# Units of two batches, 64 queries by 64 keys, in every attention stage, with the remaining text queries of eight batches in units of their own

## The chip, the cores and the metric

The kernel runs on one NeuronCore of a Trainium2 chip (trn2). The metric is the device time of one execution in microseconds. Engines are named as the profile names them: PE is TensorE, DVE VectorE, ACT ScalarE, POOL GpSimd, SP SyncE.

## The reference

Sixteen images become 64 tokens each, sixteen texts of 77 tokens pass through four transformer layers, and the 141 tokens per batch then pass one attention with a semi-local mask and one mixture of 16 experts (top 3) with a shared expert. All is float32.

```python
# four text layers; D = 128, 8 heads of 16, 16 batches of 77 tokens
h = layer_norm(x, ln1_g[l], ln1_b[l])
q, k, v = (h @ Wq[l] + bq[l]), (h @ Wk[l] + bk[l]), (h @ Wv[l] + bv[l])
scores = where(causal | pad, -inf, q k^T * scale)
x = x + softmax(scores) v @ Wo[l] + bo[l]
x = x + gelu(layer_norm(x, ...) @ W1[l] + b1[l]) @ W2[l] + b2[l]
# joint attention over 64 image + 77 text tokens (i query, j key, n = 141)
mask = (((i + j >= n - 64) & (i + j <= n)) | ((j <= 64) & (j <= n - i))) & (j <= i)
h = h + (silu(attention) * u) @ w_out.T + b_out
# experts: sigmoid affinities, top 3 of 16 by affinity + bias, normalised gates
h = h + shared_expert(norm(h)) + sum_k gate_k * expert_k(norm(h))
```

With this mask an image query sees only image keys, and a text query sees keys 0 to 70 at most; from the 13th text query on (i of 77 and more) it sees no key beyond 64.

## The kernel before

Tokens lie in 18 tiles of 128: tiles 0 to 7 hold the image tokens, 8 to 17 the text tokens (16 times 77, packed). Four engines run programs of their own that are tied by semaphores; the order in each is written out by hand. The four text layers are one loop. A pass of it has three stretches: norms and the projections to qT, kT and the values (`QK_ORDER`), attention, and the feed-forward part (`FFN_ORDER`). A joint attention over all tokens follows, then the experts: 102 steps (6 chunks of 384 tokens, 17 experts each).

Attention runs in units. PE's loop `attend_pe` does in iteration i: the scores of unit i (with the keys spread by head in `k_exp`, so that one matmul gives four heads, and a bfloat16 matmul that adds the mask), the flip of unit i-1 (transposes of the probabilities into PSUM banks 4 and 5), the mix of unit i-2 (probabilities times values, bank 6), and the transposing back of the context of unit i-3 (bank 7). `attend_dve` takes the row maximum of the scores, subtracts it (`neg_max`, `probs`), and divides the context by its denominator; `attend_act` evicts the flip (`probsT`) and takes the exponential; POOL's `spread_keys` fills `k_exp`. Other work is hung beside iterations: `TXT_SPARE`, `TOK_STEPS` and `ALL_SPARE` name the iterations in which PE projects something into the free columns of bank 6.

A text unit is one batch: 77 queries by 77 keys, 8 heads, 16 units a layer. In the joint attention a pair of batches is three units, `text[0]`, a `PairUnit` and `text[1]`; the `PairUnit` computes the image queries of both batches, one on PSUM partitions 0 to 63 and the other on 64 to 127, with the values of two heads set block by block into `v_pair`.

```python
QK_ORDER = [("T", 0), ("QK", 0), ("T", 1), ("V", 0), ("QK", 1), ("T", 2), ("V", 1), ("QK", 2), ("V", 2)]
units += [text[0], PairUnit(pair, keys, [v_pair[:, b] for b in pair], ident_bf[:], pair_mask[:], 0), text[1]]
for stage in range(8):
    routing(0, stage)      # DVE, 13 tiles, all of it ahead of the first expert step
```

The output groups after the joint attention (`OUT_GROUPS`, six of them) are normed, turned and routed in two parts: the first four groups early, the last two late. Part 0 of the routing (13 tiles) stands ahead of the expert steps, part 1 (5 tiles) beside steps 1 to 8; the shared expert is the last of the 17. A matmul of float32 is two records of MATMUL in the trace.

## Time and profile before

| | |
|---|---|
| median of 3 runs | 704.43 us (704.38 to 705.04) |
| profiled execution | 705.76 us, span 703.9 us, mean granted clock 0.964 |
| PE | busy 643.8 us, 91% of the span |
| DVE | busy 470.0 us, 67% |
| POOL, ACT | 331.7 us (47%), 323.0 us (46%) |
| chain that ended last | PE 79%, DVE 11%, POOL 5%, issue 3% |

Busy times overlap, so the shares do not add up to one. The chain is the part to read first: it follows the end of the kernel back to what released each step.

### The profile page before, as it was taken

Reading aid. Unit: us, or ns where it says so; the run is one execution under the profiler, and the core shown is the slowest. Engines: PE = TensorE matmul, PEld = TensorE weight load, DVE = VectorE, ACT = ScalarE, POOL = GpSimd, SP = SyncE. Lnnn points to the kernel's source line nnn. Section 1 sums busy time; section 2 is a strip of 40 time slices with the busy share of each in tenths; the row PEclk is TensorE's granted clock in tenths of the full one; section 3 lists DMA queues with packets and bytes.
Section 4 is the critical chain, followed back from the end, with each engine's and each line's share of the span. In section 5 each row is a group of like instructions: output and inputs, shape, how many; then the busy total and the mean of one; then the engine's idle time right before and its main releaser. Section 6 shows DMA issues by size and latency. Waiting matters only on the chain.

```text
span 703.9 us, 14154 instructions
## 1 busy us (share of the span) xinstructions
PE 643.8 (91%) x4848; PEld 537.0 (76%) x4848; DVE 470.0 (67%) x1218; ACT 323.0 (46%) x586; POOL 331.7 (47%) x358
## 2 busy tenths in 40 slices
PE   0489999999999999999996989998779999999997
PEld 0268877788777887678874458887769999999996
DVE  3856767667666676766768346688876666666664
ACT  2124463344633445435462245664455555555553
POOL 6643325533335333353245065555535555555554
PEclk9979999999999999999999899998589999999999
DMA  8000001000010000100001001110000000000000
GB/s 268 16 13 1 2 5 42 11 0 0 4 41 11 0 0 4 41 0 0 0 0 45 1 0 47 47 46 12 1 0 2 13 2 11 0 11 11 1 13 12
DMA packets 11982, 12.95 MB, mean 18 GB/s; under 512 B 2489, under 2 KB 9993, under 8 KB 11818
## 3 DMA queue, kind: packets, MB, share of 16 engines
q1 hardware_dynamic: 10186, 10.46, 5.1%
q10 hardware_dynamic: 1440, 1.40, 0.6%
q0 software_dynamic: 320, 0.63, 0.3%
q8 instruction: 19, 0.31, 0.2%
q14 instruction: 17, 0.14, 0.1%
HBM read 11.31 MB, written 1.18 MB: 18 GB/s over the span
## 4 chain that ended last, share of the span: by engine, by line
PE 79%; DVE 11%; POOL 5%; issue 3%; ACT 1%; DMA 1%; POOLq 0%; DVEq 0%; SPq 0%; ACTq 0%
PE ps L460 12%; PE ps L419 11%; PE ps L1214 8%; PE ps L1216 7%; PE ps L1215 7%; PE ps L443 7%; PE ps L1110 4%; DVE x_norm L602 3%; PE ps L421 3%; PE ps L1241 2%; PE ps L1079 2%; POOL rstd L611 2%; PE ps L630 2%; POOL x_tok L699 2%; PE ps L1016 1%
## 5 line engine op out<-in xcount | busy, mean ns | idle before, releaser
L574 POOL TENSOR_TENSOR k_exp<-kT,const 128x616 f32<-128x616 f32 (+1 forms) x96 | 99.0, 1040 | 138.7 <-PE ps L421 92.1
L819 POOL TENSOR_TENSOR hg_lo<-qT,hg_hi 128x384 fp32r<-128x384 f32 x102 | 104.1, 1021 | 82.8 <-ACT hg_hi L989 82.8
L419 PE MATMUL ps<-k_exp,qT 128*77 128x308 f32 (+1 forms) x320 | 106.1, 419 | 0.9 <-DVE v_pair L1516 0.9
L544 DVE TENSOR_REDUCE neg_max<-ps 77x8 f32<-77x616 f32 (+2 forms) x88 | 68.3, 776 | 55.2 <-PE ps L421 51.0
L526 ACT ACTIVATE probsT<-ps 77x616 f32<-77x616 f32 (+2 forms) x88 | 59.1, 672 | 98.4 <-PE ps L443 89.7
L1621 DVE TENSOR_TENSOR qT<-qT,ps 128x384 f32<-128x384 f32 x102 | 56.5, 554 | 53.3 <-ACT qT L980 44.9
L980 ACT ACTIVATE qT<-ps 128x384 f32<-128x384 f32 x102 | 50.2, 492 | 84.3 <-PE ps L1216 84.3
L531 ACT ACTIVATE probs<-probs 77x616 f32<-77x616 f32 (+2 forms) x88 | 61.7, 701 | 48.4 <-DVE probs L551 47.9
L460 PE MATMUL ps<-v_txt,probsT 77*77 77x68 f32 (+3 forms) x1024 | 78.3, 229 | 0.3
L460 PEld LDWEIGHTS ps<-v_txt,probsT 77*77 77x77 f32 x1024 | 76.6, 149 | 1.1 <-DVE ctx_sb_t L564 1.1
L551 DVE TENSOR_TENSOR probs<-ps,neg_max 77x616 f32<-77x616 f32 (+2 forms) x88 | 68.4, 777 | 3.0
L1214 PE MATMUL ps<-h_hi,w_lo 128*128 (+1 forms) x204 | 69.7, 341 | 0.0
L1216 PE MATMUL ps<-h_lo,w_hi 128*128 (+1 forms) x204 | 68.8, 337 | 0.0
L1215 PE MATMUL ps<-h_hi,w_hi 128*128 (+1 forms) x204 | 68.8, 337 | 0.0
L443 PEld LDWEIGHTS ps<-const,probs 77*77 77x77 f32 (+1 forms) x640 | 54.4, 147 | 15.4 <-issue 5.7
L1631 DVE TENSOR_TENSOR qT<-qT,ps 128x384 f32<-128x384 f32 x96 | 53.3, 555 | 13.0 <-PE ps L1241 3.6
L602 DVE TENSOR_SCALAR x_norm<-x_tok,mv,rstd 128x128 f32<-128x128 f32 x118 | 46.6, 499 | 21.7 <-POOL rstd L611 21.7
L443 PE MATMUL ps<-const,probs 77*77 77x77 f32 (+1 forms) x640 | 57.5, 233 | 3.4 <-ACT probs L531 2.8
L617 PE MATMUL ps<-const,x_norm 128*128 128x128 f32 x120 | 23.1, 314 | 33.5 <-DVE x_norm L602 32.4
L989 ACT ACTIVATE hg_hi<-qT 128x384 fp32r<-128x384 f32 x102 | 52.7, 516 | 0.8 <-DVE wait_carrier L1625 0.4
L419 PEld LDWEIGHTS ps<-k_exp,qT 128*77 128x77 f32 x320 | 42.8, 155 | 13.4 <-issue 1.7
L609 POOL TENSOR_TENSOR veps<-mv,eps_t 128x3 f32<-128x3 f32 (+2 forms) x36 | 7.3, 204 | 90.3 <-DVE mv L595 90.3
(182 smaller groups left out, 1285.5 us busy)
## 6 DMA issues: line engine op xcount, KB each, us to landing
w_stage<-in_w_exp SPq DMA_DIRECT2D x17, 192.0 KB, 2.4
w_t<-in_w SPq DMA_DIRECT2D x8, 256.0 KB, 2.7
out_tokens<-x_tok SPq DMA_DIRECT2D x6, 192.0 KB, 2.1
patches<-in_patches SPq DMA_DIRECT2D x1, 1024.0 KB, 11.4
w_qkv_t<-in_w_qkv SPq DMA_DIRECT2D x4, 192.0 KB, 2.3
row<-in_row SPq DMA_DIRECT2D x4, 192.0 KB, 3.5
x_norm<-in_pos SPq DMA_DIRECT2D x1, 576.0 KB, 9.4
jrow<-in_jrow ACTq DMA_DIRECT2D x1, 328.0 KB, 7.4
```

The costliest lines, as they stand in the source:

```text
L419: nc.tensor.matmul(dst, qT[:, u.qcol:u.qcol + u.nq], u.kslot[:, 4 * half:4 * half + 4, 0:u.nk], start=True, stop=False, skip_group_check=True)
L443: last = nc.tensor.transpose(ps[0:u.nk, 4 + h // 4, (h % 4) * u.nq:(h % 4 + 1) * u.nq], probs[0:u.nq, j % 2, h // 4, (h % 4) * u.nk:(h % 4 ...
L460: last = nc.tensor.matmul(ps[0:u.nq, 6, lo * VW:(h + 1) * VW], probsT[0:u.nk, j % 2, h // 4, (h % 4) * u.nq:(h % 4 + 1) * u.nq], u.vals[0: ...
L531: nc.scalar.activation(probs[0:u.nq, i % 2, :, 0:4 * u.nk], probs[0:u.nq, i % 2, :, 0:4 * u.nk], ACT.Exp).then_inc(probs_sb, 1)
L544: nc.vector.tensor_reduce(neg_max[0:u.nq, i % 2, :].rearrange("p (a h) -> p a h", a=2), scores_at(i, u).rearrange("p a (h k) -> p a h k", ...
L551: nc.vector.tensor_tensor(probs[0:u.nq, i % 2, :, 0:4 * u.nk].rearrange("p a (h k) -> p a h k", h=4), scores_at(i, u).rearrange("p a (h k) ...
L574: last = nc.gpsimd.tensor_tensor(dst[:, :, at:at + n], kT[:, col:col + n].unsqueeze(1).broadcast_to([P, NH, n]), head_mask.unsqueeze(2).br ...
L602: last = nc.vector.tensor_scalar(x_norm[:, t, :], x_tok[:, t, :], mv[:, t, 0:1], rstd[:, t:t + 1], ALU.subtract, ALU.mult)
L819: nc.gpsimd.tensor_tensor(hg_lo[:, r % 2, :], hg_t[:, r % 2, :], hg_hi[:, r % 2, :].bitcast(F32), ALU.subtract).then_inc(hglo_sb, 1)
L1214: nc.tensor.matmul(dst, w_lo[:, e, w * D:(w + 1) * D], x_hi, start=start, stop=False)
L1215: nc.tensor.matmul(dst, w_hi[:, e, w * D:(w + 1) * D], x_hi, start=False, stop=False)
L1216: return nc.tensor.matmul(dst, w_hi[:, e, w * D:(w + 1) * D], x_lo, start=False, stop=stop)
```

## The change

All attention runs in units of two batches now, 64 queries by 64 keys each: in a text layer 8 such units (queries 0 to 63 of each text, whose keys are 0 to 63 by causality), in the joint attention 16 (8 of the image queries, 8 of the last 64 text queries). What is left of the text queries, 13 a batch in a layer and 14 in the joint attention, is done for eight batches at once by a `TailUnit`, two in each attention: its queries are spread by head (`q_exp`, on POOL) and its keys are not. The context of a tail comes out transposed, with head pairs on 32 partitions each, and DVE writes it straight into `ctxT`. A text layer needs the values of the odd heads on partitions 64 to 127 for that (`odd_values`, 16 more matmuls of 64 columns, and two more evictions on DVE), and ACT copies those of the even heads (`even_values`). Around this: the steps of the side work are renumbered for the shorter loops, the memsets of `v_joint` and `gateT` on POOL are gone from the start (that of `gateT` moves into the joint attention), the bias over all tiles (5.08 us on POOL) becomes four pieces on DVE, only three output groups are early (`OUT_EARLY`), the routing has three parts (4, 6 and 8 tiles) with the last two beside expert steps 1 to 14, and the shared expert comes first in a chunk, so that step 0 needs no gates. `HEAD` goes from 13 to 20, which moves steps between the unrolled start and the end of the loop.

```diff
-OUT_EARLY = 4
+OUT_EARLY = 3
+ROUTE_GROUPS = [(0, 1), (1, OUT_EARLY), (OUT_EARLY, NO)]
+ROUTE_STEPS = {**{r: [(1, r - 1)] for r in range(1, 9)}, 9: [(2, 0)], 10: [(2, 1)], 11: [(2, 2), (2, 3)], 12: [(2, 4)],
+               13: [(2, 5), (2, 6)], 14: [(2, 7)]}
-TXT_SPARE = {11: (8, 2, 2), 12: (10, 2, 2)}
+TXT_SPARE = {9: (8, 2, 2), 10: (10, 2, 2)}
-TOK_STEPS = {3: 0, 4: 1}
+TOK_STEPS = {7: 0, 8: 1}
+BIAS_STEPS = {6: (0, 5), 8: (5, 5), 10: (10, 4), 12: (14, 4)}
+TXT_UNITS = [("main", 0), ("main", 1), ("tail", 0), ("main", 2), ("tail", 1)] + [("main", p) for p in range(3, B // 2)]
+JOINT_UNITS = [u for p in range(B // 2) for u in
+               [("main", p), ("image", p)] + ([("tail", p)] if p < 2 else [])]
...
+        def tail_scores(i, u):
+            for half in range(2):
+                dst = ps[0:u.rows, 2 * (i % 2) + half, 0:4 * u.nk]
+                nc.tensor.matmul(dst, u.mask_l, u.mask_rs[half], start=True, stop=False, skip_group_check=True)
+                for k in range(4):
+                    n = 4 * half + k
+                    last = nc.tensor.matmul(dst[:, k * u.nk:(k + 1) * u.nk],
+                                            q_exp[:, u.no, n * u.rows:(n + 1) * u.rows], u.keys(u.batches[n]),
+                                            start=False, stop=(k == 3), skip_group_check=True)
...
+        def tail_mix(j, u):
+            for n in range(TAIL_BATCHES):
+                for c in range(NH // 2):
+                    at = (n % 4) * u.rows + 2 * c * u.n
+                    nc.tensor.matmul(ps[c * 2 * HD:(c + 1) * 2 * HD, 6, n * 2 * u.n:(n + 1) * 2 * u.n],
+                                     v_all[0:u.nk, u.batches[n], c * 2 * HD:(c + 1) * 2 * HD],
+                                     probsT[0:u.nk, j % 2, n // 4, at:at + 2 * u.n], start=True, stop=True)
...
+            for side in range(2):
+                for c in range(NH // 2):
+                    h = 2 * c + side
+                    last = nc.tensor.matmul(ps[c * 2 * HD:(c + 1) * 2 * HD, 6, den:den + TAIL_BATCHES * u.n],
+                                            side_ones[side][0:u.nk], by_batch[:, :, :, h * u.n:(h + 1) * u.n],
+                                            start=(side == 0), stop=(side == 1), skip_group_check=True)
...
+        def tail_context(dve, j, u, at):
...
+            nc.vector.reciprocal(tail_rec[:, 0:m], ps[:, 6, 2 * m:3 * m])
+            nc.vector.tensor_scalar(even, both[:, :, 0, :], even_head, None, ALU.mult).then_inc(tail_part, 1)
...
-            nc.gpsimd.memset(v_joint[:], 1.0).then_inc(s_zero, 1)
             nc.gpsimd.memset(v_pair[:], 0.0).then_inc(s_zero, 1)
-            nc.gpsimd.memset(gateT[:].bitcast(F32), 0.0).then_inc(s_zero, 1)
...
+                    if b >= 4:
+                        pool.wait_ge(scores_psum, l * N_TXT + TXT_UNITS.index(("main", (b - 4) // 2)) + 1)
+                    spread_keys(b, T0 + b * S_TXT)
+                    if b in (3, 5):
+                        pool.wait_ge(q_sb, l * NG + NG)
+                        spread_queries((b - 3) // 2, TXT_TAIL, MAIN)
...
-                    if i == 13:
+                    if i == 10:
                         norm_moments(dve, TXT_GROUPS[0], second_norm(1))
-                    if i == 15:
+                    if i == N_TXT + 1:
                         norm_apply(dve, TXT_GROUPS[0], second_norm(1))
...
+            act.wait_ge(k_sb, LAYERS * NG + NA)
+            nc.scalar.activation(k_joint[:, :, 0:S_IMG], kT[:, 0:T0].rearrange("p (b k) -> p b k", b=B), ACT.Copy)
+            nc.scalar.activation(k_joint[:, :, S_IMG:], kT[:, T0:T0 + TXT_TOKENS].rearrange("p (b k) -> p b k", b=B)
+                                 [:, :, 0:K_JOINT - S_IMG], ACT.Copy).then_inc(kjoint_sb, 1)
...
+                e = (e - 1) % (E + 1)
```

PE, in the middle of a text layer's attention, before: one whole unit (scores and mask, flip, mix of the unit before it, context turned back).

```order
L419 MATMUL ps<-k_exp,qT 77x308
L421 MATMUL ps<-txt_mask,mask_l_bf 77x308
L419 MATMUL ps<-k_exp,qT 77x308
L421 MATMUL ps<-txt_mask,mask_l_bf 77x308
L443 MATMUL ps<-const,probs 77x77 x8
L460 MATMUL ps<-v_txt,probsT 77x68 x5
L460 MATMUL ps<-v_txt,probsT 77x51
L460 MATMUL ps<-v_txt,probsT 77x34
L460 MATMUL ps<-v_txt,probsT 77x17
L515 MATMUL ps<-const,ctx_sb_t 128x77
```

PE in the same place now, iteration 4 of a text layer: the scores of the second tail (L490, L493), the flip of a main unit (L502), the mix of the first tail (L530 and its denominators L538), and after it the scores of a main unit (L475, L481).

```order
L490 MATMUL ps<-txt_mask,tail_l_txt 104x308
L493 MATMUL ps<-kT,q_exp 104x77 x4
L490 MATMUL ps<-txt_mask,tail_l_txt 104x308
L493 MATMUL ps<-kT,q_exp 104x77 x4
L558 REGISTER_ALU
L502 MATMUL ps<-const,probs 128x128 x4
L530 MATMUL ps<-probsT,v_all 32x26 x32
L538 MATMUL ps<-probsT,const 32x104 x8
L580 MATMUL ps<-const,ctx_sb_t 128x128
L551 REGISTER_ALU
L475 MATMUL ps<-k_exp,qT 64x256 x4
L481 MATMUL ps<-txt_mask,mask_l_bf 64x256 x4
```

A main unit is 4 matmuls of scores, 4 of masks, 4 turns and 8 mixes where two text units had 4, 4, 16 and 16; a tail is 10, 8 and 40.

DVE at the end of a text layer's attention, now: the contexts of the last two main units (r_den, ctx_sb_t), between them the residual add of tiles 10 and 11 (L1571), the moments of the first output group (L688), and behind them its norm (L695).

```order
L648 RECIPROCAL r_den<-ps 128x8
L649 REGISTER_ALU
L652 TENSOR_TENSOR ctx_sb_t<-ps,r_den 128x128
L1571 TENSOR_TENSOR x_tok<-x_tok,ps 128x256
L1465 REGISTER_ALU
L678 BN_STATS stats<-x_tok 128x6 x2
L685 REGISTER_ALU
L686 MEMSET wait_carrier 1x1
L688 BN_AGGR mv<-stats 128x2 x4
L648 RECIPROCAL r_den<-ps 128x8
L649 REGISTER_ALU
L652 TENSOR_TENSOR ctx_sb_t<-ps,r_den 128x128
```

Before, the moments stood in iteration 13 and the norm in iteration 15 of a loop that ended with iteration 18; now they stand in iterations 10 and 11 of one that ends with iteration 12.

## Rows read from the trace of the kernel before

**Rows 1.** The page: engine busy times, and the chain that ended last.

```profile
PE 643.8 (91%) x4848; PEld 537.0 (76%) x4848; DVE 470.0 (67%) x1218; ACT 323.0 (46%) x586; POOL 331.7 (47%) x358
...
PE 79%; DVE 11%; POOL 5%; issue 3%; ACT 1%; DMA 1%; POOLq 0%; DVEq 0%; SPq 0%; ACTq 0%
```

**Rows 2.** Timeline of PE, one text unit of layer 1: start us, us.

```profile
149.85 0.68 PE L419 MATMUL ps<-k_exp,qT 128*77 128x308 f32 x2
...
151.71 1.22 PE L460 MATMUL ps<-v_txt,probsT 77*77 77x68 f32 x16
...
152.88 0.68 PE L419 MATMUL ps<-k_exp,qT 128*77 128x308 f32 x2
```

**Rows 3.** Timeline of the joint attention, a pair unit and its neighbours.

```profile
440.84 1.08 PE L430 MATMUL ps<-k_exp,qT 128*64 128x256 f32 x8
...
442.08 0.70 PE L443 MATMUL ps<-const,probs 77*71 77x77 f32 x8
442.29 0.69 DVE L544 TENSOR_REDUCE neg_max<-ps 128x8 f32<-128x512 f32 x1 [0.72 <-PE ps L435]
...
443.74 0.63 ACT L531 ACTIVATE probs<-probs 128x512 f32<-128x512 f32 x1 [0.24 <-DVE probs L551]
...
445.04 0.60 PE L453 MATMUL ps<-const,probs 128*128 128x128 f32 x4
...
445.48 1.22 PE L460 MATMUL ps<-v_joint,probsT 71*77 71x68 f32 x16
...
448.48 0.67 PE L472 MATMUL ps<-v_pair,probsT 128*64 128x68 f32 x16
...
449.08 0.28 PE L515 MATMUL ps<-const,ctx_sb_t 77*128 77x77 f32 x1
```

**Rows 4.** Group by line and form: busy us, mean ns, idle before.

```profile
L574 POOL TENSOR_TENSOR k_exp<-kT,const 128x512 f32<-128x512 f32 x16 | 16.8, 1047 | 19.9 <-ACT kT L908 19.9
```

**Rows 5.** Timeline of PE, values of the odd heads.

```profile
397.51 0.68 PE L1135 MATMUL ps<-jw,hT 128*64 128x64 f32 x8
```

**Rows 6.** Timeline: ends of layer 1's attention, and a root on POOL.

```profile
127.88 0.74 PE L419 MATMUL ps<-k_exp,qT 128*77 128x308 f32 x2
...
173.36 1.02 POOL L611 TENSOR_TENSOR rstd<-veps,half_t 128x4 f32<-128x4 f32 x1
...
176.45 0.72 PE L443 MATMUL ps<-const,probs 77*77 77x77 f32 x8
...
178.70 1.10 DVE L602 TENSOR_SCALAR x_norm<-x_tok,mv,rstd 128x128 f32<-128x128 f32 x4
...
182.65 1.10 PE L1079 MATMUL ps<-hT,w_t 128*128 128x512 f32 x2
```

**Rows 7.** Windows of 1 us, PE: busy share, granted clock (0.50 is 1.2 GHz).

```profile
33.00:34.00 1.00, 0.00 (x0) 0.50 0.00 0
...
43.00:44.00 1.00, 1.00 (x6) 1.00 0.00 0
...
500.00:501.00 1.00, 1.00 (x7) 0.50 0.03 8
```

**Rows 8.** Timeline of the start: a memset on POOL, norms on DVE.

```profile
24.19 6.26 DVE L602 TENSOR_SCALAR x_norm<-x_tok,mv,rstd 128x128 f32<-128x128 f32 x3 [0.51 <-POOL rstd L611]
...
27.88 2.02 POOL L711 MEMSET gateT<- 128x2304 f32 x1
```

**Rows 9.** Timeline of the joint attention's ends and of the routing.

```profile
413.82 0.68 PE L419 MATMUL ps<-k_exp,qT 128*77 128x284 f32 x2 [0.94 <-DVE v_pair L1516]
...
480.78 0.60 PE L453 MATMUL ps<-const,probs 128*128 128x128 f32 x4
...
498.51 5.57 PE L1185 MATMUL ps<-w_gate,hT 128*128 128x16 f32 x26
...
504.96 0.36 DVE L1579 TENSOR_TENSOR kT<-kT,jrow 128x208 f32<-128x208 f32 x1
...
513.92 2.32 PE L1206 MATMUL ps<-const,gates 128*32 128x128 f32 x10 [2.92 <-DVE gates L1607]
```

More of the change, by code:

```diff
@@ L182, in __call__, with keys, context, tails @@
     def __call__(self, k):
+        return self.l * N_TXT + k
+    def keys(self, k):
         return self.l * B + k
+    def context(self, k):
+        return self.l * (B // 2) + k
+    def tails(self, k):
+        return self.l * 2 + k
     def group(self, g):
@@ new lines, in joint_units @@
+        def joint_units():
+            units, rows = [], PAD_ROW + 1
+            for kind, p in JOINT_UNITS:
+                if kind == "tail":
+                    units.append(TailUnit(
+                        p, JOINT_TAIL, 0, K_JOINT, lambda b: k_joint[:, b, :], tail_l_joint[0:S_TXT, :],
+                        [joint_mask[0:S_TXT, :].unsqueeze(1).broadcast_to([S_TXT, 4, K_JOINT])] * 2))
+                    continue
+                image = kind == "image"
+                mask = (ident_bf[0:rows, 0:MAIN], (image_mask if image else main_mask)[0:rows, :])
+                units.append(pair_unit(
+                    p, [b * S_IMG if image else T0 + b * S_TXT + S_TXT - MAIN for b in (2 * p, 2 * p + 1)],
+                    [mask, mask], 2 * p + image, image * P))
@@ L532, in attend_act @@
                                          ACT.Exp).then_inc(probs_sb, 1)
-                if 0 <= i - 3 < n and (i - 3) % group_size == group_size - 1:
-                    act.wait_ge(c_psum, at(i - 2))
-                    evict_ctx((i - 3) // group_size)
+                if 0 <= i - 3 < n and not units[i - 3].tail and units[i - 3].ctx_no % 2 == 1:
+                    no = units[i - 3].ctx_no
+                    act.wait_ge(c_psum, at.context(no + 1))
+                    evict_ctx(no // 2)
                 beside(i)
+        def tail_context(dve, j, u, at):
+            m = TAIL_BATCHES * u.n
+            both = ps[:, 6, 0:2 * m].rearrange("p (b s q) -> p b s q", b=TAIL_BATCHES, s=2)
+            even, total = (t[:, 0:m].rearrange("p (b q) -> p b q", b=TAIL_BATCHES) for t in (tail_even, tail_sum))
+            dve.wait_ge(o_psum, at(j + 1))
+            nc.vector.reciprocal(tail_rec[:, 0:m], ps[:, 6, 2 * m:3 * m])
+            nc.vector.tensor_scalar(even, both[:, :, 0, :], even_head, None, ALU.mult).then_inc(tail_part, 1)
+            dve.wait_ge(tail_part, at.tails(u.no + 1))
+            nc.vector.scalar_tensor_tensor(total, both[:, :, 1, :], odd_head, even, ALU.mult, ALU.add
+                                           ).then_inc(tail_mid, 1)
+            dve.wait_ge(tail_mid, at.tails(u.no + 1))
+            first = T0 + u.batches[0] * S_TXT
+            dst = ctxT[:, first:first + TAIL_BATCHES * S_TXT].rearrange("p (b q) -> p b q", b=TAIL_BATCHES)
+            nc.vector.tensor_tensor(dst[:, :, u.at:u.at + u.n], total,
+                                    tail_rec[:, 0:m].rearrange("p (b q) -> p b q", b=TAIL_BATCHES), ALU.mult
+                                    ).then_inc(ctx_sb, 1)
         def attend_dve(dve, units, at, beside):
             n = len(units)
+            pairs = 0
             for i in range(n + 2):
@@ L1019, in values, with odd_values @@
                     last.then_inc(v_psum, 1)
+                def odd_values(m):
+                    if m == 1:
+                        pe.wait_ge(v_sb, l * 4 + 1)
+                    for b in range(8 * m, 8 * m + 8):
+                        col, at = T0 + b * S_TXT, (b % 8) * (D // 2)
+                        last = nc.tensor.matmul(
+                            ps[MAIN:P, ODD_BANKS[m], at:at + D // 2], hT[:, col:col + MAIN],
+                            w_qkv_t[:, 2 * D:3 * D].rearrange("p (c s w) -> p c s w", s=2, w=HD)[:, :, 1, :],
+                            start=True, stop=True)
+                    last.then_inc(vodd_psum, 1)
                 for what, g in QK_ORDER:
@@ L1569, in _ @@
                 norm_moments(dve, group, out_base + g + 1)
-            for g in (4, 5):
+            for g in range(OUT_EARLY, NO):
                 norm_apply(dve, OUT_GROUPS[g], out_base + g + 1)
```

607 lines of the change are left out of this document (332 added, 275 removed).

## The prediction

> **What bounds the kernel now.** I read the page first, then the chain, then the timelines of the stretches that the change touches. The page shows PE busy for 91% of the span, and the chain that ended last lies on PE for 79% of it [rows 1]. In the middle of a text layer one unit follows the next every 152.88 - 149.85 = 3.03 us with no idle row on PE [rows 2]: there a microsecond less of PE's work is a microsecond less of time, until another engine or the way through them takes over. Three kinds of stretches are otherwise: the end of each text attention, the path from the joint attention to the first expert step, and the start, where PE waits for DVE and POOL.
>
> **The unit that replaces two.** The trace already has a unit of two batches, 64 by 64. Its scores with mask take PE from 440.84 to 442.08, 1.24 us; its flip from 445.04 to 445.48, 0.44; its mix from 448.48 to 449.08, 0.60 [rows 3]. The turning back of a context adds 0.1 to 0.2 (152.88 - 151.71 = 1.17 for 16 records of mix and one such turn, against which 16 records are about 1.05). A main unit now has four mask matmuls of 64 columns for two of 128; they lie pairwise on different halves of the partitions, as the scores do, so I add 0.05 and bound it by 0.2. That is **2.46 us** (2.4 to 2.6) in place of 6.07.
>
> Is PE still the limit at 2.46? The way from the end of one unit's scores to its flip is 442.08 to 443.74 + 0.63 = 444.37, so 2.3 us with a wait [rows 3], and all other PE work of an iteration lies in between: it just fits. DVE needs 0.69 twice, about 0.5 for the context: 2.0. POOL spreads keys for two batches, 2 x 1.05 = 2.1 [rows 4]. All three lie under 2.46, but by 0.1 to 0.4 only; side work on DVE will show.
>
> **The tail units**, which no row shows. Scores: 16 records with 104 stationary columns. 77 stationary columns go at 67 to 73 ns a record (1.17 / 16) [rows 2]; scaled by columns that is 90 to 95, plus two masks: 1.7 us. Flip: eight turns of 104 columns, between 0.11 each for 128 (0.44 / 4) and less: 0.7. Mix: 64 records of 26 columns on four column strips, and 16 records of 104 columns for the denominators. The nearest rows are the pair mix, 0.60 / 16 = 37 ns a record on two strips in turn, and the odd values, 0.68 / 8 = 85 ns a record on one strip [rows 5]. I take 37, since here too strips alternate: 2.4 + 0.6 = 3.0 us. Upper end 85 for all of them: 6.8 us. Lower end, four strips at twice the pair's rate: 1.6 + 0.4. So a tail is **5.4 us**, from 4.4 to 9.2; there are ten of them. On DVE its context is four operations on 104 columns. The nearest price is 0.69 for 512 elements [rows 3], which bounds them at 2.8, under the 4.9 us that PE needs for that iteration.
>
> The Trainium skill (TensorEngine Tiling, Instruction Overhead) says that every matmul costs some 60 cycles however few columns it has. By that page the 64 records of 26 columns would take 64 x 25 ns = 1.6 us at full clock, an estimate that would put the tails 0.8 us lower each; the pair mix at 37 ns for 68 columns doesn't contradict it, and no row here has so few columns on a strip.
>
> **A text layer.** Laid out step by step, with the same side work as before (values 3, two tokenizer projections, one residual projection), the way from the first scores to the last is 8 x 2.46 + 2 x 5.4, less the last flip and mixes, plus side work and 0.4 for a first wait on keys: 31.0 us, where it was 176.45 - 127.88 = 48.6 [rows 6]. **-17.6.** PE gets 32 more records of odd values, 0.68 for 8 with the end of the last one in it, 32 x 76 to 85 ns: **+2.4**; POOL's second spread of keys hides behind them. Their evictions on DVE (2 x 0.7) fall into its idle time; if they didn't, another 1.4.
>
> The end of the attention gets worse. Before, the last scores were done at 176.45 and the first hidden matmul stood at 182.65, 6.2 us later, with no norm in the way [rows 6]. Now the norm's inputs are complete only in iteration 10 of 12: after mix 8 come on DVE a context, the add and statistics (1.4), moments (0.5), on POOL the root (0.2 + 1.02 [rows 6]), on DVE the norm (1.1), on PE four turns (0.5), on ACT the eviction (0.8). That chain starts 4.1 us after the last scores and ends 10.0 after: **+3.8**. In these six microseconds PE has some 2.5 us of work. At 33 us, when PE waited for norms, the granted clock was 0.50 (1.2 GHz), and at 43, after PE had taken work again, it was 1.00 [rows 7]. I expect such a drop here, four times. How long it lasts no row fixes; between nothing and the 9 us from 34 to 43 I take 4.6 at half clock, of which half is lost: **+2.3** (0 to 4.5). Sum of a layer: -17.6 + 2.4 + 3.8 + 2.3 = -9.1, four times **-36.5**.
>
> **The start.** Three norms took DVE 6.26 us from 24.19 while POOL ran three memsets, the last (2.02 us) ending at 29.90 [rows 8]; four of them took 1.10 at the end of an attention [rows 6]. Two of the memsets are gone, so the norms should end 3.5 earlier. The odd values of layer 0 run at the low clock and give 0.5 back: **-3**.
>
> **The joint attention.** From its first scores (413.82) to its last (480.78) it is 67.0 us [rows 9]. Now 16 x 2.46 + 2 x 5.6 = 50.6 with the side work, and the last six iterations have 3 to 4 us of DVE work each (joins, gates, statistics), so +2. Before it, ACT copies keys into `k_joint`, which PE waits for: +1.3. The bias pieces on DVE (3 us in all) use up DVE's slack. Behind it, eight tiles are late instead of five, +1.7. **-11.4.** Routing: part 0 took from 504.96 to 513.92, 9.0 us, for 13 tiles [rows 9], and PE waited at its end. For 4 tiles I take 4.5, and PE has two expert steps to do meanwhile: -3.5. The other 14 tiles are routed beside steps 1 to 14, where DVE has some 0.6 us a step free: +1.5. **-2.**
>
> **Sum:** -36.5 - 3 - 11.4 - 2 = -52.9, and +3 for waits of iterations in which side work meets the narrow margin of 0.1 us: about -50. From the profiled execution's own 705.8 us that is 655.8; the median is 1.3 below the profiled one, so **654**.
>
> **The rivals.** *Slow tails.* At 85 ns a record a tail is 9.2 us, ten of them +38: 692. For it: the one-strip row. Against it: strips alternate. *The clock falls in the tails.* At 500 us PE counts as busy 1.00 and the clock stays at 0.50, while 26 records of 16 columns run, 5.57 us long [rows 7, 9]. Narrow matmuls do not lift it, and ten tails with 26 columns on a quarter of the array might let it fall; +2.3 each: 677. Against it: a tail's mix is only 3 us between wide matmuls. *It goes better.* The ends keep their clock (-9) or the tails take 4.4 (-10): 635 to 644. *Slower than before.* The clock is at 1.2 GHz through the attention stretches, because they have too much waiting and too many narrow matmuls. PE work there is 4 x 31 + 50 = 174 us, which would double: 828. It decides from the point where 50 of the 174 us, 29%, are at half clock. Against it: the present pair units run at full clock. The Trainium skill (TensorEngine Tiling, Key Properties) says that a change of tiling mode drains the engine; every main unit changes four times between 64 and 128 columns. The pair unit's rows hold that cost already, so it stays out of the sum. *It does nothing*: excluded where PE has no idle row and its work shrinks by a third.
>
> **How the numbers follow.** Forecast 0.53 (641 to 668); slow tails 0.13; clock in the tails 0.15; better 0.14; slower than before 0.03; unforeseen waits that leave 695 to 703, 0.02. The range of 8 in 10 reaches into both neighbours: 636 to 684. Faster by over 0.2% (about what a measurement of this kernel can tell) 0.96, within 0.01, slower 0.03.
>
> **What would show it.** In the profile after: main units 2.4 to 2.6 us apart; a tail's mix near 3.0; a wait of PE for the norm (x_norm) at the end of each text attention, and a clock of 0.50 behind it; three norms at the start in under 3.5 us; gates ready before PE asks. I am wrong if POOL's key spreading or the way over DVE and ACT sets the distance of the units (2.8 or more), which would add 0.4 x 48 = 19 us, or if the tails cost what the first rival says.

## The result, and the profile after

The changed kernel takes **633.12 us** (median of 4 runs, 632.25 to 633.52), the kernel before 704.73 in the runs beside it: ratio 0.898, 95% interval 0.8965 to 0.8996. The forecast was 654, with a range of 636 to 684; the measured time lies 3 us below the range, on the side of the rival called *it goes better*, whose 635 to 644 it passes by 2 us. Below, differences between kernels are given through their ratios to the kernel before, times 705 us, since the chips differ by 0.2%; an interval of plus or minus 0.2% is 1.4 us.

The page of the changed kernel, the lines that answer to [rows 1]:

```profile
span 630.2 us, 13978 instructions
...
PE 553.0 (88%) x4892; PEld 450.2 (71%) x4892; DVE 417.6 (66%) x1143; ACT 283.2 (45%) x545; POOL 325.6 (52%) x350
...
PE 67%; DVE 11%; issue 9%; POOL 8%; ACT 3%; POOLq 0%; DMA 0%; SPq 0%; DVEq 0%; ACTq 0%
```

PE has 91 us less to do, and the span is 73.7 us shorter; the rest went into waits. PE's share of the chain fell from 79% to 67%, while "issue", time in which an engine waits for nothing that the profile shows, rose from 3% to 9%.

Timeline of PE, the first tail unit of layer 1 and its neighbours (start us, us; L490 and L493 scores, L530 and L538 mix, L475 the next unit's scores):

```profile
115.48 0.30 PE L490 MATMUL ps<-txt_mask,tail_l_txt 97*104 97x308 bf16 x1
...
117.17 0.60 PE L502 MATMUL ps<-const,probs 128*128 128x128 f32 x4
...
119.81 0.94 PE L508 MATMUL ps<-const,probs 104*77 104x104 f32 x8 [0.32 <-ACT probs L596]
120.68 0.67 PE L519 MATMUL ps<-v_pair,probsT 128*64 128x68 f32 x16
...
123.66 0.72 PE L530 MATMUL ps<-probsT,v_all 77*32 77x26 f32 x62
...
124.23 0.54 PE L538 MATMUL ps<-probsT,const 77*32 77x104 f32 x14
124.71 0.33 PE L580 MATMUL ps<-const,ctx_sb_t 128*128 128x128 f32 x1
```

Scores 117.17 - 115.48 = 1.69 (forecast 1.7), flip 120.68 - 119.81 = 0.87 (0.7). The mix is the surprise: 124.71 - 123.66 = **1.05 us in place of 3.0**; its 64 narrow records take 0.54, some 9 ns each.

Timeline of PE, first and last scores of layer 1's attention and the way to the hidden layer, as [rows 6]:

```profile
110.86 1.08 PE L475 MATMUL ps<-k_exp,qT 128*64 128x256 f32 x8
...
138.70 0.66 PE L502 MATMUL ps<-const,probs 128*128 128x128 f32 x4
...
147.10 1.11 PE L710 MATMUL ps<-const,x_norm 128*128 128x128 f32 x4 [2.16 <-DVE x_norm L695]
...
149.08 2.08 PE L1210 MATMUL ps<-hT,w_t 128*128 128x512 f32 x2 [0.66 <-ACT hT L967]
```

From the first scores to the last it is 138.70 - 110.86 = 27.8 us (48.6 before), from there to the first hidden matmul 10.4 (6.2 before). That pair of hidden matmuls takes 2.08 where it took 1.10 [rows 6]: PE's clock has fallen. Windows of both kernels over 9 us around the first hidden matmul (the last three numbers: granted clock, DMA share, GB/s), first of the kernel after, then of the kernel before:

```profile
143.00:152.00 9.00, 5.78 (x31) 3.51 (x32) 5.36 (x26) 1.71 (x4) 2.26 (x4) 0.71 0.00 0
```

```profile
182.00:191.00 9.00, 8.63 (x43) 5.13 (x42) 6.14 (x26) 7.13 (x12) 2.94 (x6) 1.00 0.03 7
```

The start, timeline of DVE and PE, as [rows 8]:

```profile
24.44 2.45 DVE L695 TENSOR_SCALAR x_norm<-x_tok,mv,rstd 128x128 f32<-128x128 f32 x3 [0.51 <-POOL rstd L704]
...
32.46 1.10 PE L1127 MATMUL ps<-w_qkv_t,hT 128*77 128x128 f32 x8 [2.96 <-DVE qT L1545]
...
37.92 1.08 PE L475 MATMUL ps<-k_exp,qT 128*64 128x256 f32 x8
```

The joint attention, timeline of PE, as [rows 9]:

```profile
355.69 1.08 PE L475 MATMUL ps<-k_exp,qT 128*64 128x256 f32 x8 [1.96 <-ACT k_joint L1029]
...
405.16 0.66 PE L502 MATMUL ps<-const,probs 128*128 128x128 f32 x4
...
415.88 1.12 PE L710 MATMUL ps<-const,x_norm 128*128 128x128 f32 x4 [2.98 <-DVE x_norm L695]
...
432.08 3.59 PE L1314 MATMUL ps<-w_gate,hT 128*128 128x16 f32 x16 [0.58 <-ACT hT L965]
435.51 0.67 PE L1344 MATMUL ps<-h_hi,w_lo 128*128 128x384 f32 x1
...
441.18 0.44 PE L1372 MATMUL ps<-gateT,select 128*128 128x384 f32 x1 [0.68 <-ACT gateT L1084]
```

With the first scores of each attention as marks, the two spans compare as follows.

| stretch | before | after | difference |
|---|---|---|---|
| start to first scores | 42.68 | 37.92 | -4.8 |
| three layers, first scores to first scores | 256.30 | 218.14 | -38.2 |
| fourth layer and joint projections | 114.84 | 99.63 | -15.2 |
| joint attention, first scores to last | 66.96 | 49.47 | -17.5 |
| last scores to first expert step | 27.95 | 30.35 | +2.4 |
| expert steps to the end | 195.2 | 194.7 | -0.5 |
| span | 703.9 | 630.2 | -73.7 |

The pair that was profiled lies apart by 2 us more than the medians do (705.76 and 632.25 for 704.73 and 633.12), so 73.7 stands for a difference of 71.6.

### The profile page after: what moved, and what is told of

It reads as the page before. It is cut to its first block, busy times and chain, and to the rows that moved or that the text cites. A ratio compares the mean times of both kernels' runs of the same rounds, so it can differ in the third digit from the quotient of the medians.

```text
span 630.2 us, 13978 instructions
## 1 busy us (share of the span) xinstructions
PE 553.0 (88%) x4892; PEld 450.2 (71%) x4892; DVE 417.6 (66%) x1143; ACT 283.2 (45%) x545; POOL 325.6 (52%) x350
## 4 chain that ended last, share of the span: by engine, by line
PE 67%; DVE 11%; issue 9%; POOL 8%; ACT 3%; POOLq 0%; DMA 0%; SPq 0%; DVEq 0%; ACTq 0%
PE ps L1344 8%; PE ps L1346 8%; PE ps L1345 8%; PE ps L1241 6%; PE ps L1210 5%; PE ps L475 5%; PE ps L502 3%; PE ps L519 3%; POOL k_exp L659 3%; PE ps L1372 2%; PE ps L493 2%; DVE x_norm L695 2%; POOL rstd L704 2%; PE ps L710 2%; PE ps L723 2%
## 5 line engine op out<-in xcount | busy, mean ns | idle before, releaser
L659 POOL TENSOR_TENSOR k_exp<-kT,const 128x512 f32<-128x512 f32 x80 | 83.8, 1066 | 73.4 <-ACT kT L978 29.2
L591 ACT ACTIVATE probsT<-ps 128x512 f32<-128x512 f32 (+2 forms) x58 | 37.4, 645 | 59.3 <-PE ps L502 49.1
L1774 DVE TENSOR_TENSOR qT<-qT,ps 128x384 f32<-128x384 f32 x96 | 53.2, 555 | 10.4 <-PE ps L1372 1.3
L629 DVE TENSOR_REDUCE neg_max<-ps 128x8 f32<-128x512 f32 (+2 forms) x58 | 40.9, 705 | 25.1 <-PE ps L481 12.1
L475 PE MATMUL ps<-k_exp,qT 128*64 128x256 f32 x384 | 51.7, 390 | 4.8 <-POOL k_exp L659 2.8
L695 DVE TENSOR_SCALAR x_norm<-x_tok,mv,rstd 128x128 f32<-128x128 f32 x118 | 39.6, 408 | 22.9 <-POOL rstd L704 22.9
L596 ACT ACTIVATE probs<-probs 128x512 f32<-128x512 f32 (+2 forms) x58 | 37.2, 641 | 28.1 <-DVE probs L636 28.1
L1210 PE MATMUL ps<-hT,w_t 128*128 128x384 f32 (+1 forms) x96 | 45.1, 603 | 2.9 <-ACT hT L967 2.9
L636 DVE TENSOR_TENSOR probs<-ps,neg_max 128x512 f32<-128x512 f32 (+2 forms) x58 | 41.1, 708 | 2.0
L1344 PEld LDWEIGHTS ps<-h_hi,w_lo 128*128 128x128 f32 x204 | 38.9, 191 | 0.2
L1345 PEld LDWEIGHTS ps<-h_hi,w_hi 128*128 128x128 f32 x204 | 38.9, 191 | 0.0
L1346 PEld LDWEIGHTS ps<-h_lo,w_hi 128*128 128x128 f32 x204 | 38.8, 190 | 0.0
```

Source lines behind the costliest of these rows:

```text
L475: nc.tensor.matmul(ps[k * MAIN:(k + 1) * MAIN, 2 * (i % 2) + half, 0:4 * MAIN], qT[:, u.qcols[k]:u.qcols[k] + MAIN], u.kslots[k][:, 4 * ha ...
L659: nc.gpsimd.tensor_tensor(kview(b), kT[:, col:col + MAIN].unsqueeze(1).broadcast_to([P, NH, MAIN]), head_mask.unsqueeze(2).broadcast_to([P ...
L695: last = nc.vector.tensor_scalar(x_norm[:, t, :], x_tok[:, t, :], mv[:, t, 0:1], rstd[:, t:t + 1], ALU.subtract, ALU.mult)
L1210: nc.tensor.matmul(ps[:, HIDDEN_BANKS[j % 5], 0:nt * P], w_1_t[:, f * D:(f + 1) * D], hT[:, t0 * P:(t0 + nt) * P], start=True, stop=True). ...
L1344: nc.tensor.matmul(dst, w_lo[:, e, w * D:(w + 1) * D], x_hi, start=start, stop=False)
L1345: nc.tensor.matmul(dst, w_hi[:, e, w * D:(w + 1) * D], x_hi, start=False, stop=False)
```

## The experiments

Each kernel differs from the changed kernel by the edit shown.

**1 and 2. Is the tail's mix cheap, and why?** The first doubles its narrow matmuls:

```diff
-            for n in range(TAIL_BATCHES):
+            for n in [*range(TAIL_BATCHES), *range(TAIL_BATCHES)]:
                 for c in range(NH // 2):
```

> The 32 narrow matmuls of every tail's mix (64 records) are issued twice, ten tails; the result stays the same. Theory (a record costs about 9 ns, as the changed kernel's trace has it: 64 in 0.54 us, and PE sets the length of a tail's iteration): 0.55 us more a tail, +5.5 us, 638.5. Rival 1 (the forecast's price of 37 ns a record is right in general, and the trace's row is flattered by overlap with something that a second set would lose): +2.4 a tail, +24, 657. Rival 2 (a tail's iteration is set by DVE, ACT or POOL, and its mix is hidden): within 1 us of 633.

Measured: 651.11 us (median of 4), ratio 0.9236 (0.9211 to 0.9262), so **+18.0**. No theory had that. Timeline of PE in this kernel, layer 0's first tail, and then two rows of its waits (us in total, times, longest us):

```profile
51.98 1.25 PE L530 MATMUL ps<-probsT,v_all 77*32 77x26 f32 x124
54.34 0.22 PE L530 MATMUL ps<-probsT,v_all 77*32 77x26 f32 x2 [1.10 <-issue]
```

```profile
PE ps L530 <- issue: 6.5, 6, 1.6
PE ps L1158 <- issue: 5.5, 3, 2.0
```

124 records run within 1.25 us, still at 9 to 10 ns, and then PE stands still for 1.10 us with nothing to wait for in the program. The changed kernel has neither of these two rows in its waits.

From the first narrow record of a mix to the context turned back behind it, the ten mixes take 24.1 us in all where they took 10.6: of these 13.5 us, 6.5 are waits named issue, in six of the ten, and 320 more matmuls at 17 ns are 5.5. The three waits at the top of a layer (L1158) add little, though they are 5.5 us long: they stand in place of waits for x_norm and qT, and from the last scores of a layer to the next layer's first it is 45.2, 45.0 and 45.5 us for 45.6, 45.8 and 44.8. Most of the rest is the clock: 1.6 us behind the wait of 1.37 us in layer 3 (granted clock 0.72 from 281 to 287 us), as much at the joint attention's start, and 1.3 at the start of the kernel. So the execution price in the theory held, and a second price came up: that of getting instructions to PE.

The profile has a trace of that. These are its DMA rows for the 16 KB packets of a queue named instruction (packets, MB, share), first in the changed kernel, then in the kernel of the third experiment below, then in this one:

```profile
q8 instruction: 19, 0.31, 0.2%
```

```profile
q8 instruction: 20, 0.33, 0.2%
```

```profile
q8 instruction: 48, 0.79, 0.5%
```

Between 94 and 260 us, in layers 1 and 2, the first two kernels have no such packet and this one has 21, nine in a pass of the loop: so in each pass instructions are brought in again. The reading that the longer loop no longer fits where they are held wasn't tested by itself. Ahead of each of the nine waits such a packet was under way or had landed at most 1.2 us before. So this kernel doesn't test the length of a burst alone; it also makes the loop longer, and that falls on the top of a layer too.

The second kernel exchanges the two loops, so that eight matmuls in a row go to one strip of 32 columns:

```diff
-            for n in range(TAIL_BATCHES):
-                for c in range(NH // 2):
+            for c in range(NH // 2):
+                for n in range(TAIL_BATCHES):
```

> The loops of a tail's mix are exchanged: all eight batches on one strip of 32 columns, then the next strip. The same 32 matmuls of 26 columns, nothing more. Theory (the low price comes from four strips that work at the same time when successive records alternate): the 64 records take 1.4 to 2.4 us in place of 0.54, +0.9 to +1.8 a tail, +9 to +18, so 642 to 651. Rival (a record of 26 columns is simply short, whatever strip the one before was on): 0.54 us again, 633 within 1.

Measured: 644.84 us (median of 4), ratio 0.9147 (0.9132 to 0.9161), **+11.7**, and in the timeline of PE:

```profile
50.46 1.81 PE L530 MATMUL ps<-probsT,v_all 77*32 77x26 f32 x61
...
127.07 0.33 PE L580 MATMUL ps<-const,ctx_sb_t 128*128 128x128 f32 x1
```

The row of layer 1's tail begins at 124.86, so the mix is 127.07 - 124.86 = 2.21 in place of 1.05; +1.16, ten times, is the +11.7. Same matmuls, same sizes, another order: 64 records cost 1.7 us on one strip after the other and 0.54 in turn over four. The rival (short because narrow) is out. Each of these matmuls has values of its own to load as well; whether it is the matmuls or their loads that overlap on different strips, this run doesn't tell. A repetition of half the narrow matmuls tells how far the burst goes:

```diff
-            for n in range(TAIL_BATCHES):
+            for n in [*range(TAIL_BATCHES), *range(TAIL_BATCHES // 2)]:
```

> Half of the narrow matmuls of a tail's mix are issued a second time: 96 records in place of 64 (128 in the run that doubled them, which cost 18 us, with waits named issue of 1.1 us in the first tail's mix of each layer and of up to 2.0 at the top of a layer). Theory (a burst runs at 9 ns a record as long as instructions stand ready, and what cost 18 us is the supply of instructions running dry): the extra 32 records cost their 0.28 us a tail, +3, with no or few issue waits, 636; at most +6. Rival (every extra record costs the same 28 ns, and the 0.54 us was never the whole price): +9, 642.

Measured: 636.79 us (median of 5), ratio 0.9034 (0.9019 to 0.9050), **+3.7**. Timeline of PE, layer 0's two tails:

```profile
50.43 0.99 PE L530 MATMUL ps<-probsT,v_all 77*32 77x26 f32 x94
...
56.42 0.89 PE L530 MATMUL ps<-probsT,v_all 77*32 77x26 f32 x81
58.00 0.29 PE L530 MATMUL ps<-probsT,v_all 77*32 77x26 f32 x12 [0.69 <-issue]
```

One such wait in ten tails; 2.8 us of execution and 0.7 of waiting make the 3.7. The time is as the theory had it. The one wait stands in layer 0, with a packet of instructions landed 0.7 us before it; in layers 1 and 2, where none is brought in, no burst of 96 has a wait. Of the bursts of 128, four have none either. So what goes with the waits is that instructions are being brought in while a burst uses them up; how long a loop, or a burst, may be without it, these runs don't fix.

**3. The start.** Two memsets of idle buffers come back to POOL:

```diff
+            nc.gpsimd.memset(k_exp[:], 0.0).then_inc(s_zero, 1)
             nc.gpsimd.memset(v_pair[:], 0.0).then_inc(s_zero, 1)
+            nc.gpsimd.memset(q_exp[:], 0.0).then_inc(s_zero, 1)
```

> POOL sets two idle buffers (128x2048 and 128x1792, 14% fewer elements than the two that the change took away from the start) in the same place as before, beside DVE's first norms. Theory (the start gained 4.8 us: the norms by 3.8 and the rest by PE's clock, which did not fall in the shorter wait): the three norms take 5.5 to 6.3 us again, QK work at the start is at half clock, +4 to +5 us, 637 to 638. Rival 1 (only the norms' own delay counts): +2.5 to +3, 636. Rival 2 (the start is set by something else, gathers or weights): within 1 us.

Measured: 638.17 us (median of 5), ratio 0.9048 (0.9024 to 0.9072), **+4.7**. Timelines of DVE, PE and POOL:

```profile
24.37 5.72 DVE L695 TENSOR_SCALAR x_norm<-x_tok,mv,rstd 128x128 f32<-128x128 f32 x3 [0.51 <-POOL rstd L704]
```

```profile
24.35 1.81 POOL L802 MEMSET k_exp<- 128x2048 f32 x1
26.09 1.91 POOL L803 MEMSET v_pair<- 128x2176 f32 x1
```

```profile
35.66 1.99 PE L1129 MATMUL ps<-w_qkv_t,hT 128*77 128x128 f32 x8 [4.96 <-DVE qT L1547]
...
42.69 1.08 PE L475 MATMUL ps<-k_exp,qT 128*64 128x256 f32 x8
```

A third memset, of `q_exp`, runs from 27.95 to 29.54. The norms take 5.72 in place of 2.45 and end some 0.6 us behind the last memset: three norms, at other places 0.34 us each, were held by POOL's memsets. PE then waits 4.96 in place of 2.96, and after that the same eight matmuls take 1.99 in place of 1.10, at half clock. First scores at 42.69, 4.8 later.

The half of the theory on the norms is shown. The other half, that the shorter wait keeps the clock, holds for some executions only. The kernel of experiment 4 has the start of the changed kernel, and in its trace:

```profile
32.46 1.99 PE L1127 MATMUL ps<-w_qkv_t,hT 128*77 128x128 f32 x8 [3.49 <-DVE qT L1551]
```

Among the twelve profiled kernels that have this start, the changed one with them, five take 17.7 us from the first turn of x_norm to the first scores, at full clock, and seven 19.1 to 19.3, with matmuls at half clock behind a wait of 3.1 to 3.6 us; with the memsets back it is 22.5. So the memsets cost 3.3 us with the clock down in both, and another 1.5 against an execution that kept it, as the changed kernel's profiled one did. Whether an execution gets that 1.5 is luck: the program up to there is the same.

**4. What the clock costs at the end of a text attention.** PE works through its waits:

```diff
+                def fill(n):
+                    for _ in range(n):
+                        nc.tensor.transpose(ps[:, 5, 0:P], ident, ident)
                 def hidden_first(i):
                     if i == N_TXT + 1:
+                        fill(16)
                         norm_transpose(pe, TXT_GROUPS[0], norm_no(l, NG + 1), T2_BANKS[0])
                     if i == N_TXT + 2:
                         pe.wait_ge(s_w1, l * 16 + 16)
+                        fill(6)
                         hidden(0, 0)
```

> At each text attention's end PE turns the identity into a bank that nobody reads: 16 times ahead of its wait for the normed tokens (idle for 2.16 us there) and 6 times ahead of the first hidden matmul. Theory (in a layer about 2 us are lost to the half clock behind those waits, and the clock falls because PE idles): granted clock 1.00 through the stretch, the first pair of hidden matmuls 1.0 us in place of 2.08, -1.5 to -2 a layer, 625 to 627. Rival 1 (what costs is the wait of 10 us for the chain itself, not the clock): within 1 us of 633. Rival 2 (the filling itself delays the turns): 633 to 637.

Measured: 627.58 us (median of 5), ratio 0.8891 (0.8870 to 0.8911), **-6.3**, 1.6 a layer. Timeline of PE and the window over the same stretch:

```profile
143.78 1.97 PE L1215 MATMUL ps<-const 128*128 128x128 f32 x16
146.01 0.66 PE L710 MATMUL ps<-const,x_norm 128*128 128x128 f32 x4 [0.27 <-DVE x_norm L695]
...
147.54 1.13 PE L1210 MATMUL ps<-hT,w_t 128*128 128x512 f32 x2
```

```profile
143.00:152.00 9.00, 8.63 (x64) 6.02 (x62) 5.86 (x31) 3.94 (x6) 2.26 (x4) 1.00 0.02 7
```

Nothing reads what is turned. Clock 1.00 where it was 0.71, the first hidden pair 1.13 in place of 2.08. The wait for the normed tokens ends when it did before; only the speed behind it differs. So the clock's share of that end is measured by itself: 1.6 us a layer by the time. The traces say rather more: from a layer's first scores to the next layer's it is 70.4 us three times, for 72.9, 73.1 and 72.1, so 2.3 a layer; in this profiled execution the clock was down at the kernel's start (its row in experiment 3), which took 1.4 back.

**5. The wait itself.** The norm of the first group one iteration earlier:

```diff
-TXT_SPARE = {9: (8, 2, 2), 10: (10, 2, 2)}
+TXT_SPARE = {6: (8, 2, 1), 9: (10, 2, 2)}
...
-                        take_stats((t0, nt), l * ADDS + (k + 1), i == 10)
+                        take_stats((t0, nt), l * ADDS + (k + 1), i == 9)
-                    if i == 10:
+                    if i == 9:
                         norm_moments(dve, TXT_GROUPS[0], second_norm(1))
-                    if i == N_TXT + 1:
+                    if i == 10:
                         norm_apply(dve, TXT_GROUPS[0], second_norm(1))
+                    if i == N_TXT + 1:
```

> In the text attention tiles 8 and 9 get their residual projection in iteration 6 in place of 9, tiles 10 and 11 in 9 in place of 10; the first group's moments are then formed in iteration 9 and its norm in iteration 10 of 12, one iteration earlier each. Theory (the way norm, four turns, eviction sets the first hidden matmul; the trace has PE waiting 2.16 us for x_norm there): the wait for x_norm gone or under 0.3 us, first hidden matmul 2 us sooner after the last scores, and with a shorter wait the half clock shorter as well, -2 to -3.5 a layer, 619 to 625. Rival 1 (what ends there last is PE's own work and the last context, which have another 1.5 us to go): -0.5 to -1 a layer, 629 to 631. Rival 2 (an earlier projection takes the place of something in the dense iterations): within 1 us of 633.

Measured: 619.35 us (median of 5), ratio 0.8780 (0.8764 to 0.8796), -14.2. In this kernel tiles 8 and 9 of the residual stream take wrong values, because in iteration 6 the second tail's mix and the projection share columns of bank 6. The next kernel has `5: (8, 2, 1)` in its place:

> As the run with the norm one iteration earlier, but the projection of tiles 8 and 9 stands in iteration 5. In iteration 6 its columns of bank 6 were those that the second tail's mix also fills, so that run's residual stream took wrong values from there, with the same instructions; here the columns are free. Theory (the time does not hang on the values): 619 to 620 again. Rival (iteration 5 is a worse place, for PE or DVE): 621 to 624.

Measured: 618.80 us (median of 5), ratio 0.8767 (0.8745 to 0.8788), **-15.1**, 3.8 a layer. Timeline of PE and its window:

```profile
135.15 0.66 PE L502 MATMUL ps<-const,probs 128*128 128x128 f32 x4
...
141.28 0.66 PE L710 MATMUL ps<-const,x_norm 128*128 128x128 f32 x4 [0.37 <-DVE x_norm L695]
...
142.81 1.13 PE L1210 MATMUL ps<-hT,w_t 128*128 128x512 f32 x2 [0.76 <-ACT hT L967]
```

```profile
139.00:150.00 11.00, 9.28 (x53) 5.58 (x54) 7.08 (x31) 6.85 (x12) 3.11 (x5) 1.00 0.02 6
```

The wait is down from 2.16 to 0.37 us, the way from the last scores to the hidden layer from 10.4 to 7.7, and with the short wait the clock stays at 1.00. I had given it up to 3.5 a layer. By the traces a layer is 68.6 us for 72.1 to 73.1: the way is 2.7 shorter, the attention ahead of it 0.5 longer (28.3 for 27.8), and the rest, some 2 us, is about the clock's share of experiment 4.

**6. The joint attention's two ends.** The wait for the copied keys moves to where they are used:

```diff
                         pe.wait_ge(qexp_sb, at.tails(u.no + 1))
+                        if isinstance(at.l, int):
+                            pe.wait_ge(kjoint_sb, 1)
...
-            pe.wait_ge(kjoint_sb, 1)
```

> PE no longer waits for the copied keys (k_joint) ahead of the joint attention's first scores, but ahead of the first tail's, two units later. Theory (PE's 1.96 us of idle time there is due to ACT's two copies alone; before the change it was 0.94 for v_pair): first scores 1.0 us sooner and, if ACT's copies then don't hold up its first probsT and exp, the whole of it is kept: -1 to -1.5. Rival (ACT is in the copies when the first unit's turn comes and passes the delay on): within 0.5 us of 633.

Measured: 632.90 us (median of 5), ratio 0.8966 (0.8954 to 0.8978): -1.1, with an interval that overlaps that of the changed kernel, so by time alone it is open. In its timeline PE's wait ahead of the first joint scores is 0.83 us, for `k_exp` and no longer for the copies, in place of 1.96, and the next wait (for ACT's exp) is 1.09 in both: the profile bears out the theory's -1.1.

At the other end the last contexts are turned back before the norm, and DVE's gate and norm go ahead of its joins:

```diff
-                after(i)
+                if not isinstance(at.l, int):
+                    after(i)
                 if 0 <= i - 3 < n and not units[i - 3].tail:
...
+                if isinstance(at.l, int):
+                    after(i)
...
             def joint_beside(i):
+                if i == 18:
+                    gate_context(2)
+                if i == 19:
+                    norm_apply(dve, OUT_GROUPS[0], out_base + 1)
```

> At the joint attention's end the last contexts are turned back ahead of the four turns of x_norm in place of behind them (at 416.79 in the changed kernel's trace, though the context was ready at 413.21), and DVE takes the gate of group 2 and the norm of group 0 ahead of joins and statistics. Theory (30.4 us from the last scores to the first expert step, with 6.2 us of waits of PE in it, are a chain over the last context, its gate, the late projections and their norms): -2.5 to -4, 629 to 631. Rival (the chain runs over something else, POOL's roots or w_lo): within 1 us.

Measured: 632.59 us (median of 5), ratio 0.8959 (0.8936 to 0.8981): -1.5, under the -2.5 to -4 of the theory and again not clear of the changed kernel. Timeline of PE:

```profile
408.42 0.66 PE L502 MATMUL ps<-const,probs 128*128 128x128 f32 x4
...
426.11 4.42 PE L1317 MATMUL ps<-w_gate,hT 128*128 128x16 f32 x20 [0.62 <-ACT hT L968]
...
437.45 0.67 PE L1347 MATMUL ps<-h_hi,w_lo 128*128 128x384 f32 x1
```

The way is 29.0 us in place of 30.4. The waits moved (DVE now waits 1.88 us for POOL, which scales the queries behind a root), and the 20 early logits run at half clock, 4.42 us in place of 2.38: that gives back 2 us.

**7. All of it.** The edits of 5 (at 5) and 6 together:

> The norm one iteration earlier (projection in iteration 5), the wait for copied keys at the tail and the order at the joint attention's end, together. Theory: the stretches are apart, so the differences add: -13.8, -0.2 and -0.5 give 618 to 619, less about 1 if the joint end keeps what it gained before the logits. Rival: 616 or less, the joint edits are worth more together (a kernel of the same instructions had 615.7).

Measured: 615.11 us (median of 5), ratio 0.8718 (0.8706 to 0.8730), **-18.5**; the sum of the three is 15.1 + 1.1 + 1.5 = 17.7. By the ratios they add. The expectation's 618 to 619 came from differences of plain times (-0.2 and -0.5 for the two joint edits), which leave out that the kernel before was 0.8 to 1.0 us slower in those later runs; the time lies where its rival had it. The same three edits with the projection in iteration 6 (and so with wrong values in tiles 8 and 9) were expected to add within 1 us too, and took 615.72, ratio 0.8730 (0.8717 to 0.8744), -17.7 for a sum of 14.2 + 1.1 + 1.5 = 16.8. With two further edits:

```diff
             low_weights(16)
-            out_root(1)
             scale_by_context(4, 8)
             scale_by_context(5, 8)
+            out_root(1)
...
+                if g == OUT_EARLY + 1:
+                    fill(10)
                 pe.wait_ge(gated_sb, g + 1)
```

and four more such fillings of 6, 6, 6 and 4 turns ahead of the logits and the late turns:

> The three edits, and two more at the joint attention's end: POOL scales the last two groups' queries ahead of the root for group 1 (DVE waited 1.88 us for that scaling), and PE turns the identity into an idle bank 10, 6, 6, 6 and 4 times in its waits before the last projection, the logits and the last turns. Theory (logits at 3.6 us for 16 records and some 4 us of the first expert step run at half clock because of those waits): late logits 2 us or less, the expert step's first matmuls 0.34 apart at once, -1 for POOL and -3 for the clock against the three edits: 612 to 614. Rival 1 (the clock stays low with such short waits filled): -1 at most. Rival 2 (the fillings delay the turns): no gain or slower.

Measured: **612.56 us** (median of 5), ratio 0.8680 (0.8659 to 0.8700), -21.2 against the changed kernel and the fastest here; it computes the same. The time is as expected, the reason only in part. Timeline of PE:

```profile
406.21 2.41 PE L1318 MATMUL ps<-w_gate,hT 128*128 128x16 f32 x20
...
410.58 0.69 PE L715 MATMUL ps<-const,x_norm 128*128 128x128 f32 x2 [0.71 <-DVE x_norm L700]
411.06 1.49 PE L1324 MATMUL ps<-const 128*128 128x128 f32 x6
...
414.17 3.53 PE L1318 MATMUL ps<-w_gate,hT 128*128 128x16 f32 x16
417.53 0.67 PE L1357 MATMUL ps<-h_hi,w_lo 128*128 128x384 f32 x1
```

```profile
411.00:420.00 9.00, 8.93 (x39) 8.40 (x38) 4.85 (x29) 3.12 (x7) 2.48 (x4) 0.50 0.00 0
```

The early logits take 2.41 us again (4.42 without the fillings in the run with the three edits), but from 411 on the clock is at 0.50 in spite of them, the late logits still take 3.53, and the first expert step begins at half clock. Whether the narrow logits or the waits of 0.7 us that were left pull it down, these runs don't tell. The way from the last scores to the first expert step is 27.7 us in place of 29.0, so 1.3 of the 2.7 us against the three edits; between the two profiled executions another 1.6 lie at the kernel's start, which neither edit touches. What each of the two edits gives wasn't measured.

## Why the prediction was off

**The failed step is a term of the sum: "Mix: 64 records of 26 columns on four column strips ... I take 37, since here too strips alternate: 2.4 + 0.6 = 3.0 us."** It measures 1.05. Ten tails at 1.8 us less than forecast (3.6 for 5.4) are 18 of the 24 us between the forecast's -50 and the -73.7 of the profiled pair (21 us between 654 and the median). The reason given for 37 ns, that strips alternate, was right; the price came from two strips in turn, and I didn't carry it on to four, except in the lower end, which at 2.0 was still twice the truth. The order of the loops shows it: 1.7 us with one strip in a row, 0.54 with four in turn. That end was taken at 1.6 us for the 64 records, 25 ns each, where twice the pair's rate would be 18 ns and 1.2 us. With tails at 4.4 the forecast is 644, so tails at their lower end could not reach 633.

The Trainium skill (TensorEngine Tiling (Array Packing), Instruction Overhead) with its some 60 cycles a matmul gave an estimate of 1.6 us for these records; the row says 0.54, and the measurement decides. With one strip in a row the records do take 27 ns each, near that figure. Another page of it (TensorE: Matmul & The Clock Gate, Measured speedup vs the span model) puts about 4 ns on each further tile of a packed group. That is nearer to the 9 ns a record here; I had not weighed it.

Point by point:
- *Main unit 2.46*: units of the joint attention follow one another at 386.63, 389.31, 391.98, 394.66 and 397.34, 2.68 apart, 0.2 over the forecast. Scores with masks take 1.23 there (386.63 to 387.86), as forecast; the flip takes 0.59 (387.86 to 388.45) where 0.44 was taken, and the turn 0.26 (389.05 to 389.31) for 0.1 to 0.2. Part of it goes with the change of column count that the prediction took to be held in the pair unit's rows: there 0.44 was read in front of matmuls of 77 columns (445.04 to 445.48). In the changed kernel a flip takes 0.44 in front of 104 columns (115.05 to 115.48) and 0.53 to 0.59 in front of 64 or 32, and a turn 0.16 in front of 104 (121.28 to 121.44) and 0.26 in front of 64.
- *A layer's attention 31.0*: 27.8. Two tails explain 3.6 of it, and the other terms balance.
- *Odd values +2.4*: two times 1.0 (106.43 to 107.50 and 109.86 to 110.86), +2.0. Right.
- *End of the attention +3.8*: +4.2 (10.4 against 6.2), by the chain that was named. Right, and shown by experiment 5.
- *Clock +2.3*: hidden layer to next attention takes 34.9 for 30.8, 4.1 more, of which 2.0 are the odd values: 2.1. Filling the waits gave back 1.6 by the time and 2.3 by the traces. Right in size and cause.
- So a layer is -12.4 (-20.7 + 4.2 + 4.1) for -9.1, and all of the 3.3 stems from the tails.
- *Start -3*: -4.8, and this stretch holds layer 0's odd values (L1138, 2.0 us), which the forecast booked with its layer; so it had -0.6 for the stretch, and missed by 4.2. The norms went as forecast, 2.45 us. What was left out is the clock: from PE's wait to the first scores it is 5.5 us, odd values included, for 6.1 without them. Of that 1.5 us is luck of the profiled execution (experiment 3).
- *Fourth layer and joint projections*: -15.2. Without the odd values, which don't stand here, and with 1.3 for the keys, the forecast is -10.2, so 5.0 missing, of which 3.6 are tails.
- *Joint attention -11.4*: -17.5 between its scores, of which 3.6 are tails. The wait for keys is 1.0 longer than the one before it (1.96 for 0.94), the way to the experts 2.4 longer. With routing the forecast was -13.4, and the last three stretches, with 1.0 for the keys, give -14.6.
- *Routing -2*: part 0 takes DVE 430.46 to 434.50, 4.0, and PE has two steps meanwhile; from the first expert step to the first gate row it is 5.7 us for 8.7, -3.0, but from there to the end 189.0 for 186.5, +2.6, where +1.5 was expected for the routing beside the steps. Half a microsecond is left of the -2.
- *+3 for collisions of side work*: nothing of it is to be seen. Of the 24 us, 18 are tails, 4.2 the start, 3 this and 1.4 the fourth layer; the way to the experts and the steps take 2.2 back, and the rest is small.
- *The rivals*: slow tails would need 85 ns a record, and even one strip in a row gives 27. The clock is 1.00 through the tails, by the window 123 to 125 us. The half clock comes at the ends only, as forecast.

## What to carry to other kernels

A matmul with few columns has no price of its own: it hangs on which strip the one before it used, and the order of two loops was worth a factor of three. Take the price from a row with the same number of strips in turn, and where there is none, let the range reach down to the factor that the number of strips would give. A wait in front of PE costs itself and then half a clock behind it: price both (the second can differ from execution to execution), look for the step that can be done an iteration earlier, and if there is none, give PE something to turn. An experiment that repeats instructions also makes the loop longer: look at the packets of instructions before a price is read off the total.

## What the runs showed of the hardware

- 64 f32 records of 26 columns in turn over four strips of 32 columns: 0.54 us, 9 ns each; one strip after the other: 1.7 us, 27 ns each.
- PE can stand still without any wait in the program (issue), after many short instructions. With 64 short records in a burst no tail had such a wait, with 96 one in ten (0.69 us), with 128 six in ten (0.3 to 1.6 us); the last kernel also had three at the top of the loop (up to 2.0 us) and brought in instructions in each pass, 48 packets of 16 KB in all for 19 and 20.
- POOL's memsets held DVE's norms: three of them took 5.72 us under 5.3 us of memsets, 2.45 under 1.9.
- A wait of 2.2 to 5.0 us sufficed for a half clock behind it (0.71 over nine microseconds, pairs of hidden matmuls at 2.08), one of 3.0 at the start didn't (matmuls at 1.10 behind it), nor did waits of 0.4 and 0.8. The same start in another kernel's run, with a wait of 3.5, had them at 1.99. So the length of a wait alone doesn't tell, and the same program can go either way.
